# Spectral copies by single images on ScalarE, a third image on VectorE, and a sign of weight rows on GpSimd

## The edit

It does four things.

1. ScalarE copies images 0 to 4, each with eight operations on one image; the pair form goes away.
2. VectorE copies images 5, 6 and 7.
3. The operation that writes -1 times half of group 0's rows moves from the end of ScalarE's copies to GpSimd, ahead of its row copy, with a wait between the two.
4. The warm-up at the start has 32 matmuls, four fewer.

```
-WARM = {"start": 36, "spec": 36, ...
+WARM = {"start": 32, "spec": 36, ...
...
-        SPEC_DVE, SPEC_ACT = (6, 7), (0, 2, 4)
+        SPEC_DVE, SPEC_ACT = (5, 6, 7), (0, 1, 2, 3, 4)
...
             for b in SPEC_ACT:
-                for im in range(IMGS):
-                    read_bank(act, "dft", b + im)
+                ps, drained = read_bank(act, "dft", b)
                 for g in range(2):
-                    for n in range(GB if g == 0 else GB - 1):
-                        dst, src, gain = spec_pair(g, n, b)
-                        nc.scalar.activation(dst, src, ACT.Identity, scale=gain)
-                for im in range(IMGS):
-                    _, drained = read_bank(act, "dft", b + im)
-                    dst, src, gain = spec_pair(1, GB - 1, b + im, 1)
-                    nc.scalar.activation(dst, src, ACT.Identity, scale=gain).then_inc(drained, 1)
-            act.wait_ge(block_w_loaded[0], 16)
-            dst, src = spec_w_copy(0)
-            nc.scalar.activation(dst, src, ACT.Copy, scale=-1.0).then_inc(spec_w_negated[0], 1)
+                    dst, src, gains = spec_copies(g, b)
+                    for n in range(GB):
+                        ins = nc.scalar.activation(dst[:, n], src, ACT.Identity, scale=gains[:, n:n + 1])
+                ins.then_inc(drained, 1)
...
             pool.wait_ge(block_w_loaded[0], 16)
+            dst, src = spec_w_copy(0)
+            nc.gpsimd.tensor_scalar(dst, src, -1.0, None, ALU.mult).then_inc(spec_w_negated[0], 1)
+            pool.wait_ge(spec_w_negated[0], 1)
             nc.gpsimd.tensor_copy(*spec_w_copy(1)).then_inc(spec_w_rows, 1)
```

More of the change, by code:

```diff
@@ L146 @@
            ("turn", A2, 0), ("down", 1, 3), ("turn", A2, 1), ("turn", A2, 2)]
-WARM = {"start": 36, "spec": 36, "inverse": 20, ("turn", L1B, 0): 6, ("turn_m", 2): 10, ("turn_m", 3): 10,
+WARM = {"start": 32, "spec": 36, "inverse": 20, ("turn", L1B, 0): 6, ("turn_m", 2): 10, ("turn_m", 3): 10,
         ("turn", L1B, 2): 10, "scores": 10}
@@ L609, in spec_copies @@
                     block_gain[rows, g, :])
[L611 to L615, removed]
         def spec_w_copy(ri):
```

## The computation

```
xn = _layernorm(x, norm1_w, norm1_b)
xf = jnp.fft.rfft2(xn.astype(jnp.float32), axes=(1, 2), norm='ortho')
xf = xf.reshape(B, h, w // 2 + 1, NB, BS)
o1 = jnp.einsum('bhwni,hwnio->bhwno', xf, w1c) + b1c
o1 = jax.lax.complex(jax.nn.relu(o1.real), jax.nn.relu(o1.imag))
xs = jnp.fft.irfft2(o1, s=(h, w), axes=(1, 2), norm='ortho')
```

## Baseline

| | us |
|---|---|
| median of 3 runs | 466.64 |
| lowest, highest run | 466.24, 469.74 |
| the profiled execution | 468.34 |
| its span, first to last instruction | 466.5 |
| TensorE busy | 424.6 (91%) |
| VectorE busy | 258.6 (55%) |
| ScalarE busy | 209.0 (45%) |
| GpSimd busy | 108.5 (23%) |

### Profiler output for the unedited kernel

The page is one execution under the profiler, slowest core; times in us unless marked ns, Lnnn a source line. Parts: engine busy times, 40 slices in busy tenths (PEclk is TensorE's granted clock), DMA queues, the critical chain, the costliest instruction groups (busy, mean ns, idle before and its releaser), DMA issues.

```text
span 466.5 us, 10110 instructions
## 1 busy us (share of the span) xinstructions
PE 424.6 (91%) x4048; PEld 321.3 (69%) x4048; DVE 258.6 (55%) x907; ACT 209.0 (45%) x302; POOL 108.5 (23%) x153
## 2 busy tenths in 40 slices
PE   8679899998778997999999989999899879999997
PEld 7567585766655774666666665766666558999996
DVE  6512745867865464254656496675675753644513
ACT  8913635221234441334465445545443266555441
POOL 5447543401233230000001020010115150510500
PEclk9978999999999997799999999999899989999999
DMA  7800700000000000000000000000000000000000
GB/s 204 202 5 14 166 17 2 0 0 1 1 1 1 0 1 1 1 1 1 1 1 2 1 2 1 1 1 1 2 1 1 1 0 2 6 13 17 1 19 17
DMA packets 10813, 8.37 MB, mean 18 GB/s; under 512 B 7853, under 2 KB 10349, under 8 KB 10605
## 3 DMA queue, kind: packets, MB, share of 16 engines
q1 hardware_dynamic: 10769, 7.74, 6.8%
HBM read 6.95 MB, written 0.79 MB: 17 GB/s over the span
## 4 chain that ended last, share of the span: by engine, by line
PE 70%; DVE 16%; ACT 7%; issue 3%; POOL 3%; DMA 1%; DVEq 0%; ACTq 0%; POOLq 0%
PE psum L1079 9%; PE psum L1070 7%; PE psum L934 6%; PE psum L723 6%; PE psum L741 4%; PE psum L850 4%; PE psum L971 4%; DVE arena L1531 3%; PE psum L909 3%; DVE stats L1260 3%; PE psum L958 3%; PE psum L790 2%; ACT arena L1111 2%; POOL rstd L1677 2%; PE psum L899 2%
## 5 line engine op out<-in xcount | busy, mean ns | idle before, releaser
L1674 POOL TENSOR_SCALAR moments<-moments 128x4 f32<-128x4 f32 (+1 forms) x35 | 8.1, 231 | 246.0 <-DVE moments L1264 246.0
L1531 DVE TENSOR_REDUCE arena<-psum 128x2 f32<-128x256 f32 x96 | 48.7, 550 | 27.6 <-PE psum L938 27.6
L1212 ACT ACTIVATE arena<-psum 128x1536 f32<-128x1536 f32 x24 | 34.8, 1452 | 64.0 <-PE psum L976 64.0
L934 PE MATMUL psum<-arena 32*128 32x256 f32 (+1 forms) x384 | 45.8, 357 | 5.9 <-DVE arena L1531 5.6
L1249 ACT ACTIVATE hidden<-psum,e_b 128x512 f32<-128x512 f32 x48 | 32.3, 688 | 31.3 <-PE psum L1070 31.0
L1079 PEld LDWEIGHTS psum<-e_w,hidden 128*128 128x128 f32 x384 | 45.2, 192 | 1.2
L1079 PE MATMUL psum<-e_w,hidden 128*128 128x96 f32 x384 | 44.9, 274 | 0.0
L1656 DVE SCALAR_TENSOR_TENSOR X<-psum,gates,X 128x96 f32<-128x96 f32 x64 | 15.9, 310 | 44.0 <-PE psum L1079 44.0
L1677 POOL TENSOR_TENSOR rstd<-moments,exponent 128x4 f32<-128x4 f32 (+1 forms) x35 | 36.5, 1043 | 2.9
L934 PEld LDWEIGHTS psum<-arena 32*128 32x128 f32 x384 | 26.0, 190 | 14.6 <-DVE arena L1531 8.9
L1279 DVE TENSOR_SCALAR normed<-X,moments,rstd 128x96 f32<-128x96 f32 x90 | 26.0, 367 | 16.4 <-POOL rstd L1677 16.4
(11 more groups left out here) (204 smaller groups left out, 868.2 us busy)
## 6 DMA issues: line engine op xcount, KB each, us to landing
arena<-in_spec_w SPq DMA_DIRECT2D x1, 1512.0 KB, 14.1
e_w<-in_L_ffn_w SPq DMA_DIRECT2D x8, 144.0 KB, 3.6
X<-in_x SPq DMA_DIRECT2D x4, 192.0 KB, 3.2
out_x<-X SPq DMA_DIRECT2D x4, 192.0 KB, 1.9
arena<-in_spec_w SPq DMA_DIRECT2D x1, 702.0 KB
const_b<-in_const_b SPq DMA_DIRECT2D x1, 592.0 KB, 14.9
const_a<-in_const_a SPq DMA_DIRECT2D x1, 354.5 KB, 4.3
qw_t<-in_qw_t SPq DMA_DIRECT2D x2, 144.0 KB, 12.9
```

The costliest lines, as they stand in the source:

```text
L934: nc.tensor.matmul(banks[e][:, q0:q0 + n], q_t[rows, j % 2, col0 + q0:col0 + q0 + P], k_t[rows, j % 2, col0:col0 + n], start=not q0, stop= ...
L1212: nc.scalar.activation(probs_t[:, i % 2], psum[:, 2:2 + STRIPS, 0:384], ACT.Exp).then_inc(group_drained["t"], 1)
L1531: ins = nc.vector.tensor_reduce(nmax[:, i % 2, t, 64 * h + HD:64 * h + HD + 33:32], psum[:, 0:2, cols], AX.X, ALU.max, negate=True)
```

## Timing with the edit

The edit saved 0.79% of the run time.

Over 19 executions each on the same chip the changed kernel has a median of 465.15 us (462.95 to 473.59) and the kernel before 469.85 us (465.87 to 476.24). The ratio is 0.9921, 95% interval 0.9894 to 0.9948: 3.7 us less, between 2.4 and 5.0. The forecast was 3.4 us less and 463.2 us. So the size of the change came out, but the predicted time is 1.95 us low: it lies 0.45 above the forecast's own range, 462 to 464.7, and only the range widened for the rivals, 461.2 to 465.7, holds it.

The account below looks back on a forecast made before the run. The prediction took successive engine waits before TensorE's spectral matmuls, then code delivery, as the bound. A start 3.32 us earlier, with code edges, gave 3.2 to 3.5 us: 466.64 - 3.4 = 463.2 us, range 462 to 464.7, with rivals 461.2 to 465.7.

Parts of the forecast that it names:

- The last release, 20.77 + 0.35 = 21.12: Start of TensorE's spectral matmuls: released by VectorE's sign at 21.12 instead of 24.44, 3.32 us earlier.
- Rival 1: GpSimd's sign ahead of the spectral matmuls takes 8.2 us; only 1.1 us gained, 465.5 us; chance 0.13.
- rival 3: GpSimd's sign, sharing memory access with VectorE's copies, takes 12.3 us; spectral start 3.0 us late, 469.7 us; chance 0.04.
- Code blocks: Spectral matmuls: code comes in blocks of 128 pairs, about 3.5 us after the edge before; pauses at the edges limit the gain.
- Rival 2: TensorE's clock stays up, and code pauses or the inverse-matmul dip go: 4.7 or 5.1 us gained; chance 0.18.
- The fills behind it end near 24 ... so they hide.: GpSimd's zero fills behind its row copy end near 24, before the folding at 26.2, so they cost nothing.
- Four fewer warm-ups at 0.: TensorE's start: VectorE's release at 7.14 hides the warm-up, so four fewer matmuls cost 0.
- 128 pairs need ... 3.4 us at half clock: Spectral matmuls: 128 pairs take 2.2 us at full and 3.4 at half clock, both under the 3.5 of a block.
- the faster clock ... is worth only these 0.2 us.: Spectral matmuls: a faster clock from the shorter gap adds only 0.2 us, since code blocks limit them.
- The base, "I suppose the median run lacks that dip": Base of 466.64 us: the median run supposedly lacks the profiled half-clock dip under the inverse matmuls, worth 1.7 us.
- Move as one, so 3.4 us reaches the end: Behind the spectral matmuls TensorE, ScalarE, VectorE and later transfers shift together, so the whole 3.4 us gain reaches the end.

Follow-up runs that it names:

- The sign alone: Kernel before with only group 0's sign (L1118) moved from ScalarE to GpSimd, ahead of its row copy: 468.92 us, ratio 0.9960.
- the copies alone: Changed kernel with group 0's sign back on ScalarE behind its 40 copies, and 36 warm-ups at the start: 469.14 us, ratio 0.9969.
- the sign twice: Changed kernel with GpSimd's sign operation done twice, one behind the other: 471.69 us, one execution.
- fills wait, again: Changed kernel with GpSimd's fills held until VectorE's sign is done, run a second time: 466.68 us, ratio 0.9919.
- pairs: Changed kernel with ScalarE's images 0 to 3 copied in pairs as before and image 4 alone: 465.13 us, one execution.

## Afterwards

### Why the prediction was right or wrong

**The last release, 20.77 + 0.35 = 21.12.** Right in the profile after: 21.19, released by VectorE. The parts: ScalarE's 40 singles end at 19.69 (forecast 19.6 to 19.7). VectorE's six copies from 13.54 to 19.83 (13.5 to 19.7); the sign behind them was to wait for the transfer and waited for them, so the third image was not quite covered and costs 0.15 us against the forecast. GpSimd's sign 4.91 us (4.3 to 5.4), its row copy over at 19.67 (by 20.3). Rival 1 and rival 3 fell with that: 8.2 and 12.3 us were far off, and the copies beside it kept a step of 1.02 us.

**The sum of the two edits.** The sign alone starts TensorE 1.63 us earlier, the copies alone 2.52, both 3.25. Neither alone gives the whole, as the order of the releases says: with the sign gone ScalarE's copies are last, with the copies short its sign is.

**Code blocks.** Right in place and nearly in time: pause at pair 151 as forecast, resumption of the third stretch at 28.07 (forecast 28.5), the next at 31.80 (32.0), and the stretches of blocks 3.46 and 3.73 us apart. Rival 2 had two forms. The pauses gone was seen at half clock (the copies alone), where it is worth nothing. The dip under the inverse matmuls gone was seen in the third run of the changed kernel: the 16 inverse matmuls took 3.57 us at a clock of 1.00 instead of 5.18, the first inverse copy came 4.68 us earlier than before, and that execution took 468.15 us all the same, since it had other dips.

**"The fills behind it end near 24 ... so they hide."** Wrong step. I looked at who waits for the fills (the fold) and not at what runs beside them. They begin within 0.3 us of the very operation that releases L784, and the two exclude each other: 1.06 us becomes 4.32, and a whole 3.3 us gain goes, as in one profiled execution of the changed kernel. How many of the others it cost, the record doesn't show. The Trainium skill, "GPSIMD Engine Reference", section "Specifications", says that GpSimd shares its SBUF interfaces with VectorE and contends with VectorE's instructions in a two-port performance mode or with two SBUF inputs. The rows agree in part: VectorE's copies out of PSUM, with one input in SBUF, are not held, and its addition L1355, with two, took 1.59 us beside a GpSimd copy (the sign twice). But beside a zero fill, in the profile after, the same addition took its usual 0.22. The one-input sign is held by both; no run tells in which mode it ran. I had this mechanism in rival 3, but against the copies, not against the sign.

**"Four fewer warm-ups at 0."** Right on average (0.9998), not in each execution: when the warm-ups run 6.51 us they end too late for 7.14, the transform starts at 7.48, and that is what lost the race.

**"128 pairs need ... 3.4 us at half clock", "the faster clock ... is worth only these 0.2 us."** Wrong step, and the reason why the profiled executions mislead. 128 pairs at half clock take 3.61 us, above the 3.5 of a block and not under it, and the clock acts on all of L784 and on what follows. L784's first 504 pairs took 12.59 us at full clock (fills wait, again) and 14.57 at half clock throughout (the copies alone). The transposes and inverse matmuls behind it, which no block of code limits, took 8.15 us at full clock (the changed kernel a third time) and 11.99 at a clock of 0.54 (the profile after). That is 2.0 and 3.8 us in place of 0.2. Over the 100 executions of before a straight line of time against time at half clock (2 x (1 - mean clock) x span, 20.5 to 42.5 us) has a slope of 0.33 us per us: about 7 us between the ends. Read off this line, the changed kernel is 3.0 us faster (standard error 0.23) at equal clock. The rest of the 4.0 between the averages goes with a shorter time at half clock, 28.8 against 31.7 us: 2.9 x 0.33 = 1.0 us. Whether the change brought that about isn't shown.

**The base, "I suppose the median run lacks that dip".** This is the step that failed the predicted time. The forecast of -3.4 us was right within the interval (2.4 to 5.0), but it was taken from 466.64, the median of three runs, two of which lay at the fast end of a spread of 10 us; over 19 runs it is 469.85, 3.21 higher. By luck the medians then lay 4.70 apart and not 3.4, which hid 1.3 of that and left the miss of 1.95. That one dip of 3.42 us made up the profiled execution's distance from the median was a supposition without a row under it, and it has the sign wrong: the profiled execution of before spent 28.6 us at half clock, and the executions of before spent 31.7 on average and never under 20.5, so the usual run has more dips than the profiled one, not fewer. The size given to the dip was right (1.7 us; 5.18 - 3.57 = 1.6 measured). From the profiled execution's own time the forecast was 464.9, 0.25 below the 465.15 measured; that is in part luck too, since 468.34 is itself 1.5 below the median of before.

**"Move as one, so 3.4 us reaches the end".** Right where the clock falls in the same places: 3.38 us at the first inverse copy and 3.66 at the end (fills wait, again), 3.17 and 3.51 (pairs). In no profile of the changed kernel itself did it fall in the same places, and there the end moved by +3.8, +4.9 and -0.2 us. At equal mean clock, 0.969 and 0.973, the executions of the two kernels lie 3 to 4 us apart.

### What to carry to other kernels

Where a change takes the last of several waits away, list what then ends together, and for each of them what a second engine touches in SBUF at that moment: work that nobody waits for can still hold the operation that everybody waits for. A wait that puts such idle work behind the critical operation had no cost here that could be told, and it takes a 0.2 us race out. When the granted clock differs from execution to execution, take the base from many runs, or compare executions with the same mean clock. To place a difference between two profiles, set the same instructions side by side and watch where the distance between them changes. Two profiled executions told 3.8 us slower here, where many executions tell 3.7 us faster.

### What the runs showed of the hardware that I had not expected

- A VectorE operation from SBUF to SBUF (48 x 1728) beside GpSimd: 1.06 us alone, 1.85 started 0.9 us ahead of the end of a GpSimd copy, 3.75 beside a GpSimd multiplication, 2.57 and 4.32 beside zero fills, which only write. In all of these it ended 0.91 to 0.92 us after the GpSimd operation that it was held by. GpSimd is held the other way round: a fill of 128 x 3 that began 0.1 us behind the sign took 1.03 us instead of 0.11 (the changed kernel a third time). VectorE's copies out of PSUM beside the same multiplication: step 1.02 instead of 1.00.
- GpSimd's multiplication by a constant costs 2.7 times its copy of the same elements (4.91 and 1.80 us).
- The same 32 warm-up matmuls took 5.38, 5.73 and 6.51 us in three profiled executions of the same program, and TensorE's time at half clock ranged from 17.6 to 45.9 us over 33 executions of it.
- Blocks of code come about 3.5 to 4.0 us apart, which is longer than 128 small matmuls at full clock (2.2 us) and about as long as at half clock (3.61). So 504 of them gained 2.0 us of 14.6 from the full clock, and not half. The Trainium skill, "Runtime: NRT & Kernel Launch", section "Instruction fetch mechanics", calls that cost mostly hidden; the rows disagree, with 0.87 to 1.52 us of each block in the open in the profile after.
